# Moving three small VectorE operations of a differential attention to GpSimd, or folding them away

**Profiler page.** One profiled execution on the slowest core, in us unless ns is written; L12 is line 12 of the kernel. 1 busy time (PEld: TensorE's weight loads), 2 busy tenths in 40 slices (PEclk: granted clock), 3 DMA queues, 4 the chain that ended last, 5 costly groups with the idle time before them and its releaser, 6 DMA issues. The chain is left out here.

```text
span 2763.2 us, 41405 instructions
## 1 busy us (share of the span) xinstructions
PE 2383.0 (86%) x13696; PEld 1874.0 (68%) x13696; DVE 1932.3 (70%) x4419; ACT 1372.6 (50%) x3717; POOL 439.3 (16%) x378
## 2 busy tenths in 40 slices
PE   7997999979999999999897879777777765999998
PEld 5665566657778777777686658655555544888887
DVE  3665488865756575657556768867777875788887
ACT  4664488854544454445411143267777773333332
POOL 2442200020000000000000000046666661000000
PEclk9998999989999999999998989888888876999999
DMA  4001087821100110011231000100000003222222
GB/s 147 11 11 62 15 153 150 152 57 35 34 11 23 34 34 11 23 34 34 102 85 39 0 1 1 51 5 5 4 4 4 8 1 141 73 62 73 69 65 58
DMA packets 67405, 130.21 MB, mean 47 GB/s; under 512 B 9944, under 2 KB 23256, under 8 KB 65880
## 3 DMA queue, kind: packets, MB, share of 16 engines
q1 hardware_dynamic: 67296, 128.81, 17.5%
HBM read 119.54 MB, written 2.69 MB: 44 GB/s over the span
## 5 line engine op out<-in xcount | busy, mean ns | idle before, releaser
L2179 POOL TENSOR_TENSOR l3a_pr<-l3a_pr,w_l3a_mask 128x1024 f32<-128x1024 f32 x32 | 78.0, 2438 | 1203.8 <-ACT l3a_pr L2226 1203.8
L2226 ACT ACTIVATE l3a_pr<-psum,l3a_nm 128x128 f32<-128x128 f32 (+1 forms) x512 | 207.4, 430 | 110.5 <-DVE l3a_nm L2334 110.5
L1135 ACT ACTIVATE l1a_pr<-psum,l1a_nb,l1a_rq 128x128 f32<-128x128 f32 (+1 forms) x256 | 127.4, 510 | 79.6 <-DVE l1a_nb L1221 71.7
L2334 DVE TENSOR_REDUCE l3a_nm<-psum 128x2 f32<-128x256 f32 (+1 forms) x256 | 124.6, 549 | 50.6 <-PE psum L2058 50.1
L2580 PE MATMUL psum<-l3f_x_hi,l3f_w_hi 128*128 128x512 f32 x384 | 151.5, 394 | 1.7 <-DVE l3f_w_lo L2666 1.7
L2630 ACT ACTIVATE l3f_sg<-psum 128x512 f32<-128x512 f32 x96 | 57.4, 598 | 192.0 <-PE psum L2582 192.0
L2581 PE MATMUL psum<-l3f_x_lo,l3f_w_hi 128*128 128x512 f32 x384 | 151.3, 394 | 0.0
L2582 PE MATMUL psum<-l3f_x_hi,l3f_w_lo 128*128 128x512 f32 x384 | 149.9, 390 | 0.0
L113 DVE TENSOR_TENSOR x_sb<-psum,x_sb 128x512 f32 (+2 forms) x44 | 36.6, 832 | 142.7 <-PE psum L1074 104.9
L2189 POOL TENSOR_TENSOR l3a_pr<-l3a_pr,l3a_ratio 128x256 f32<-128x256 f32 (+1 forms) x128 | 103.5, 830 | 171.5 <-DVE l3a_ratio L2343 171.5
L2001 PE MATMUL psum<-xT,w_l3a_q 128*128 (+1 forms) x256 | 82.7, 481 | 50.5 <-DVE l3a_raw L2373 49.5
(11 more groups left out here) (439 smaller groups left out, 7053.7 us busy)
## 6 DMA issues: line engine op xcount, KB each, us to landing
l0f_cbuf<-l0f_c_rows SPq DMA_DIRECT2D x128, 256.0 KB, 5.2
l1a_kT<-l1a_o_dram SPq DMA_DIRECT2D x64, 256.0 KB, 2.8
l3f_cbuf<-l3f_c_rows SPq DMA_DIRECT2D x64, 192.0 KB, 3.0
w_l3f_all<-l3f_all_dram SPq DMA_DIRECT2D x1, 9216.0 KB, 25.6
w_l1f_all<-l1f_c_rows SPq DMA_DIRECT2D x32, 256.0 KB, 3.2
l3f_cbuf<-l3f_c_rows SPq DMA_DIRECT2D x64, 128.0 KB, 2.9
w_l0f_w<-l0f_w_dram SPq DMA_DIRECT2D x2, 2048.0 KB, 10.3
l3f_cbuf<-l3f_c_rows SPq DMA_DIRECT2D x64, 64.0 KB, 2.6
```

The source lines that it names most:

```text
L1135: last = nc.scalar.activation(pr[:, n % 2, i, s], S[n % 2][:, i, s], ACT.Exp, bias=nb[:, n % 2, t, i:i + 1], scale=rq[:, t, 2 * n + i:2 * ...
L2226: last = nc.scalar.activation(pr[:, r, a, g, k], S[:, g, k], ACT.Exp, bias=nm[:, i % 2, g, t:t + 1], accum_out=sums[:, r, a, g, t:t + 1])
L2334: last = nc.vector.tensor_reduce(nm[:, i % 2, 2 * pair:2 * pair + 2, t], S[:, 2 * pair:2 * pair + 2, t * P:t * P + (t + 1) * P], AX.X, ALU ...
```

**Starting point.**

| what | us |
|---|---|
| time, median of 3 runs (lowest to highest) | 2765.11 (2759.39 to 2766.74) |
| the profiled execution's own time | 2765.03 |
| its span in the profile | 2763.2 |
| PE, DVE, ACT, POOL busy over the span | 2383.0, 1932.3, 1372.6, 439.3 |
| L2305, once for each of 8 sequences: first and last start | 1803.7, 2217.5 |
| L2196, once for each of 8 sequences: first and last start | 1893.3, 2298.9 |

**Task.**

```python
        q = _rope((x @ Wq).reshape(b, s, H, 2 * D))
        k = _rope((x @ Wk).reshape(b, s, KVH, 2 * D))
        v = (x @ Wv).reshape(b, s, KVH, D)
        ...
        energy = jnp.einsum('bqhad,bkhad->bahqk', qd, kd)
        energy = jnp.where(causal, NEG, energy)
        scores = jax.nn.softmax(energy / np.sqrt(D), axis=-1)
        lam = (jnp.exp(jnp.sum(lq1 * lk1, -1)) - jnp.exp(jnp.sum(lq2 * lk2, -1)) + LAM_INIT)[None, :, None, None]
        diff = scores[:, 0] - lam * scores[:, 1]
        diff = jnp.where(causal, NEG, diff)
        diff = jax.nn.softmax(diff, axis=-1)
        att = jnp.einsum('bhqv,bvhd->bqhd', diff, v)
        att = att * jax.lax.rsqrt(jnp.mean(att * att, axis=-1, keepdims=True) + EPS) * rms_w
        att = att * (1.0 - LAM_INIT)
        return att.reshape(b, s, E) @ Wo
```

**Modification.** Three operations leave VectorE. The product of the second maxima and the reciprocal sums (`nb2`) is made by GpSimd in `second_bias`: for an even step behind the difference of the following odd step, for an odd step behind the next mask. The sum of the two halves of the rotated keys (`kr`) is made by GpSimd in `add_keys`, behind the difference of step 5, for all sequences but the first. The scaled epsilon of the output norm is no longer added by an operation of its own: the extra column of the values holds the root of EPS * HD instead of 1, and the sum of squares runs over 17 columns instead of 16.

```diff
--- before.py
+++ after.py
@@ -1947,6 +1947,7 @@
         masked = sem("masked")
         scaled = sem("scaled")
         dif_ready = sem("dif_ready")
+        nm2_ready = sem("nm2_ready")
         nb_ready = sem("nb_ready")
         p_ready = sem("p_ready")
         pt_ps = sem("pt_ps")
@@ -2195,17 +2196,37 @@
                     pool.wait_ge(on_raw, b * R + R)
                     nc.gpsimd.tensor_tensor(osq[:, :, :, :], raw[:, :, :, :], raw[:, :, :, :], ALU.mult).then_inc(osq_ready, 1)
 
-                for i in range(NU):
-                    if i % 2 == 0:
-                        mask(0, i // 2)
-                    difference(0, i)
-                with pool.Fori(0, B - 1) as b:
+                def second_bias(b, i):
+                    r, heads = i // 2, part(i)
+                    pool.wait_ge(nm2_ready, b * NU + i + 1)
+                    nc.gpsimd.tensor_tensor(nb2[:, r, heads, :], nm2[:, r, heads, :], rec[:, r, 0, heads, :], ALU.mult).then_inc(nb_ready, 1)
+
+                def add_keys(b):
+                    pool.wait_ge(piece_out, b * NQ + 7)
+                    pool.wait_ge(s_ps, 2 * (b * NU + NU))
+                    nc.gpsimd.tensor_tensor(kr[:, :, :], k1[:, :, 0, :], k1[:, :, 1, :], ALU.add).then_inc(k_ready, 1)
+
+                def sequence(b, opening=False, more=True):
                     for i in range(NU):
                         if i % 2 == 0:
-                            mask(b + 1, i // 2)
-                        difference(b + 1, i)
-                        if i == 2:
-                            squares(b)
+                            mask(b, i // 2)
+                            if i > 0:
+                                second_bias(b, i - 1)
+                            elif not opening:
+                                second_bias(b - 1, NU - 1)
+                        difference(b, i)
+                        if i == 5 and more:
+                            add_keys(b)
+                        if i % 2 == 1:
+                            second_bias(b, i - 1)
+                        if i == 2 and not opening:
+                            squares(b - 1)
+
+                sequence(0, opening=True)
+                with pool.Fori(0, B - 2) as b:
+                    sequence(b + 1)
+                sequence(B - 1, more=False)
+                second_bias(B - 1, NU - 1)
                 squares(B - 1)
 
             @block.scalar
@@ -2284,7 +2305,7 @@
                 dve.wait_ge(set_up, 3)
                 nc.vector.tensor_scalar(nlam[:, :], nlam[:, :], -LAM_INIT, None, ALU.add)
                 nc.vector.tensor_scalar(gain[:, :], w["rms"], (1.0 - LAM_INIT) * float(HD) ** 0.5, None, ALU.mult).then_inc(set_up, 1)
-                nc.vector.memset(va[:, :, :, HD:HD + 1], 1.0)
+                nc.vector.memset(va[:, :, :, HD:HD + 1], float(EPS * HD) ** 0.5)
                 nc.vector.memset(va[:, :, :, HD + 1:VW], 0.0).then_inc(set_up, 1)
                 dve.wait_ge(set_up, 5)
                 nc.vector.tensor_scalar(wo[:, :, :], w["o"], gain[:, :], None, ALU.mult).then_inc(set_up, 1)
@@ -2300,8 +2321,8 @@
                 def values_in():
                     nc.vector.tensor_copy(va[:, :, :, 0:HD], OB[:, 0:TT * G * HD].rearrange("p (t g e) -> p t g e", t=TT, g=G)).then_inc(piece_out, 1)
 
-                def add_keys(count):
-                    dve.wait_ge(piece_out, count)
+                def add_first_keys():
+                    dve.wait_ge(piece_out, 3)
                     nc.vector.tensor_tensor(kr[:, :, :], k1[:, :, 0, :], k1[:, :, 1, :], ALU.add).then_inc(k_ready, 1)
 
                 def piece_in(b, i, more):
@@ -2348,8 +2369,7 @@
                     dve.wait_ge(dif_ready, s + 1)
                     for t in range(TT):
                         last = nc.vector.tensor_reduce(nm2[:, r, heads, t], pr[:, r, 0, heads, t * P:t * P + (t + 1) * P], AX.X, ALU.max, negate=True)
-                    st.do(last)
-                    nc.vector.tensor_tensor(nb2[:, r, heads, :], nm2[:, r, heads, :], rec[:, r, 0, heads, :], ALU.mult).then_inc(nb_ready, 1)
+                    last.then_inc(nm2_ready, 1)
 
                 def out_of_psum(b, i, opening):
                     s = b * NU + i - 4
@@ -2377,8 +2397,7 @@
 
                 def norm_1(b):
                     dve.wait_ge(osq_ready, b + 1)
-                    st.do(nc.vector.tensor_reduce(by_head(vv[:, :]), osq[:, :, :, 0:HD], AX.X, ALU.add))
-                    st.do(nc.vector.scalar_tensor_tensor(by_head(vv[:, :]), osq[:, :, :, HD], EPS * HD, by_head(vv[:, :]), ALU.mult, ALU.add))
+                    st.do(nc.vector.tensor_reduce(by_head(vv[:, :]), osq[:, :, :, :], AX.X, ALU.add))
 
                 def norm_2(b):
                     st.do(nc.vector.tensor_scalar(rs.bitcast(I32), vv[:, :].bitcast(I32), -0.5, MAGIC, ALU.mult, ALU.add))
@@ -2398,8 +2417,6 @@
                     for i in range(NU):
                         if not closing:
                             maxima(b, i)
-                            if i == 7 and more:
-                                add_keys(b * NQ + 7)
                         if live(i, 3, opening, closing):
                             second_maxima(b, i)
                         if i % 2 == 0 and live(i, 1, opening, closing):
@@ -2436,7 +2453,7 @@
                 rotate_queries(1, PT[1])
                 dve.wait_ge(piece_ps, 5)
                 rotate_queries(2, OT)
-                add_keys(3)
+                add_first_keys()
                 st.begin(0)
                 sequence(0, opening=True)
                 st.pad()
@@ -2458,7 +2475,7 @@
 
 
 
-L3A_STEPS = 4 * 2 + 8 + 2 + NEWTON_STEPS + LN_STEPS
+L3A_STEPS = 4 * 2 + 1 + NEWTON_STEPS + LN_STEPS
 
 
 
```

**Forecast.** The prediction took the loop over one set of score banks, with VectorE's work between maxima, as the bound. 5.7 us a sequence, 45 over eight, less some 5, made 40 us: 2725 us, range 2708 to 2747.

**Outcome.** The kernel now needs 1.7% less time.

| | before | after |
|---|---|---|
| time, median (lowest to highest), us | 2764.76 (2759.39 to 2766.74) | 2716.46 (2712.49 to 2717.61) |
| span of the profiled execution, us | 2763.2 | 2710.7 |
| VectorE busy over the span, us | 1932.3 | 1880.1 |
| GpSimd busy over the span, us | 439.3 | 456.8 |
| first to last step's first exponential in the stage, us | 469.5 (1807.0 to 2276.5) | 423.5 (1800.6 to 2224.2) |

The changed kernel takes 0.9827 of the time before (95% interval 0.9812 to 0.9843), 48.3 us less. In the two profiles the stage itself is 46.0 us shorter; the other 6.4 us by which the spans differ arose ahead of the stage, in code that is the same, and behind it both kernels take 487 us.

What follows compares the result with a forecast made beforehand.

Steps and rivals of the forecast that it cites:

- What bounds the stage: Loop over one set of score banks, no engine full; ScalarE waits for VectorE's maxima about 13.5 us a sequence.
- Step 7: Key sum and stalled product hold back the copy TensorE waits on; about 2.8 us a sequence come off the loop.
- Step 3: Stalled small product on VectorE in this step of each sequence; moving it gives about 1.0 us.
- Step 1: Stalled small product on VectorE in this step of each sequence; moving it gives about 0.7 us.
- Step 5, the epsilon: VectorE's epsilon operation in step 5 of each sequence; folding it away gives about 1.2 us.
- The 5 us deducted for GpSimd and for the first and last sequences: Some 5 us taken off the stage's 45 us gain for the end sequences and GpSimd's added work, an estimated 3 us.
- the forecast's strongest case for a slower kernel: Even-step product queued on GpSimd delays the second exponential 1 to 2 us every other step; about 2780 us; slower 0.04.
- the 59.1 us that the forecast went by: Length of a sequence in the stage, from which the change takes nearly 8 us of VectorE's work.
- 5.7 were forecast: Gain in us a sequence from steps 1, 3, 5 and 7 together; 45 us over eight sequences.
- the 40 forecast: Total gain in us: 45 over eight sequences, less some 5 for the end sequences and GpSimd.

**Why the forecast of 2725 us held, and which of its steps did not.**

**The main cause.** Most of the 48.3 us come from VectorE standing far less behind GpSimd's long instructions inside the loop of scores, maxima and exponentials. The kernel with only the small product moved gained 27.8 us of the stage, with only the key sum moved 20.5 us, with only the epsilon folded away 2.1 us; the change as a whole gained 46.0 us of the stage. The product is 0.16 us of work but had a mean of 0.56 us. Putting a second, unused product back on VectorE in the changed kernel cost 23.6 us; a reduction over the same four columns at the same place cost 3.1 us. So it isn't the count of instructions on VectorE but the wait of one kind of them. A timeline of the kernel with the second product shows the wait itself: an added product began 0.43 us after a GpSimd sum of 1.80 us, took 1.40 us and ended 0.03 us behind it.

For the key sum the wait is read from the traces, and no run separates it from the work. In the kernel before it took 0.68 us where GpSimd was idle and 2.11 us in step 7, where it began at 2094.54, 0.24 us into GpSimd's sum, and ended 0.55 us behind it. The small product of that step began at 2097.61, in GpSimd's mask, took 1.26 us and ended with it:

```profile
2094.30 1.80 POOL L2192 TENSOR_TENSOR l3a_pr<-l3a_pr 128x768 f32<-128x768 f32 x1
2096.06 2.79 POOL L2179 TENSOR_TENSOR l3a_pr<-l3a_pr,w_l3a_mask 128x1024 f32<-128x1024 f32 x1
```

The Trainium skill, page "SBUF — State Buffer", section "SBUF: two separate sides", says that VectorE and GpSimd share one pair of ports, which an instruction of VectorE in a two-port mode, or with two SBUF inputs against one of GpSimd that reads SBUF, or the one of GpSimd holds alone from its start to its end. The traces agree: the product (two SBUF inputs) waited to the end of GpSimd's sum, and the reduction (one input) took 157 to 159 ns in all of its 64 places. So these two engines held each other up where no semaphore made them meet.

**What bounds the stage: right.** The forecast named the loop over one set of score banks, with VectorE's other work between two maxima inside it. ScalarE's wait for the maxima fell from 54.6 to 34.7 us in 240, and no engine got full: the busiest in the changed kernel, ScalarE, has 48 of 60 us. VectorE's time does not count one for one, though: the 64 added reductions are 10.1 us of work and cost 3.1 us.

**Step 7: right in kind, too small.** The forecast took 2.8 us off for the key sum and the stalled product ahead of the copy on which TensorE waited. The step went from 11.55 to 7.18 us on average, 4.4 us. In the sequences whose projections stayed slow it was 3.5 to 3.6 us, so 0.7 us of the miss is in the key sum and the stalled product themselves. For the rest, the forecast had read the wait of 5.18 us but not what came behind it: in the kernel before, TensorE's granted clock had a mean of 0.72 in the 5.1 us in which it ran nothing, and the eight projections that followed ran at 0.50 (1.2 GHz) and took 3.78 us. In the changed kernel it ran nothing for 1.3 us, the clock stayed at 1.00 and the same projections took 1.99 us, in the fifth to seventh sequence, where step 7 took 6.36 us; in the third and fourth they took 3.6 us, and step 7 took 7.99. The stretches by engine, of the kernel before and of the changed one (length, PE busy and so on, granted clock behind POOL):

```profile
2094.00:2099.10 5.10, 0.00 (x0) 0.00 (x0) 5.05 (x7) 4.12 (x19) 4.77 (x3) 0.72 0.00 0
2099.10:2102.90 3.80, 3.76 (x12) 2.58 (x12) 0.00 (x0) 1.67 (x4) 0.00 (x0) 0.50 0.00 0
```

```profile
2062.90:2064.20 1.30, 0.03 (x1) 0.00 (x0) 1.26 (x4) 1.30 (x9) 1.30 (x1) 1.00 0.00 0
2064.20:2066.20 2.00, 1.98 (x12) 1.49 (x12) 0.00 (x0) 2.00 (x10) 2.00 (x4) 1.00 0.00 0
```

Of 29 such groups of eight in the stage 12 took over 3 us before and 7 after.

**Step 3: right, a little small.** 1.0 us was forecast for the stalled product there; the step went from 8.53 to 7.09 us, in the kernel with only the product moved too.

**Step 1: wrong.** 0.7 us was forecast and 0.1 came. VectorE reaches the last copy of the layer norm earlier now, while GpSimd is in its mask instead of behind it, and that copy of four columns takes 1.53 us instead of 0.17. The wait moved from one small instruction to another. That is seen in the traces of both kernels; a run without this copy's wait was not made.

**Step 5, the epsilon: wrong.** 1.2 us a sequence, nearly 10 us in all, was forecast. Alone the fold gave 2.1 us of the stage (ratio 0.999), and put back into the changed kernel the operation cost 3.4 us of the stage, 4.2 by the medians. The operation had 1.8 us on VectorE, but when it was taken out alone, TensorE's projection of step 5 fell into a stretch at 1.2 GHz, 3.73 us instead of 1.95, and most was given back. In the changed kernel steps 5 and 7 must be read together: where step 7 is the shorter, step 5 takes 7.7 to 7.8 us, and where step 7 takes 7.99, step 5 takes 6.1 to 6.2, so that the two make 14.1 to 14.2 us in each of these sequences, against 19.2 to 19.3 before. Which of the two steps gets the credit depends on where the slow stretch falls.

**What was left out and deducted.** Steps 0, 2 and 6 each gained 0.2 to 0.3 us, which the forecast didn't count; step 4 lost 0.5 us. The 5 us deducted for GpSimd and for the first and last sequences: the first sequence gained 1.5 us and the last 1.9 instead of 6.8, so this was too little for them; but GpSimd cost nothing that can be seen, since ScalarE waited for the product 3.3 us in the whole stage after and 5.7 before. So the forecast's strongest case for a slower kernel, a product that comes too late in GpSimd's queue (about 2780 us), did not come true: the product takes 0.20 us, and VectorE's had waited for the same GpSimd instruction.

**The sum.** A sequence in the middle takes 61.5 us in the kernel before; the 59.1 us that the forecast went by are a mean with the shorter first ones in it. It gained 6.8 us where 5.7 were forecast: step 7 gave 1.6 us more, step 3 and the uncounted steps 1.1 more together, and steps 1, 4 and 5 (0.7 us shorter on average) 1.6 less. Eight times 6.8 are 54 us, the two ends take 10 of them back and the second sequence gives 2, which makes the 46.0 us of the stage against the 40 forecast. So terms that were 2.7 us too small and others that were 1.6 us too large partly cancelled, and the 5 us too little taken off for the ends cancelled more: that the total came within 9 us owes something to luck.

**Open.** The product and the key sum gave 27.8 and 20.5 us alone, 48.3 together, but 42.6 in the kernel that has both and the epsilon's operation. By the medians it is 46.8 alone and 42.7 together, 4.1 us less. Which step loses them was not isolated; the lengths of steps 4, 5 and 7 vary with where TensorE's slow stretch falls. What sets that place from one sequence to the next was not isolated either.

**What to carry to other kernels.**

A small instruction whose time in the trace varies tenfold (0.16 to 1.50 us for one of four columns) is waiting, not working: look at what the other engine runs as it starts and ends, and price it by where its wait falls in the loop. Moved to the engine on which it waited, which had slack, it cost only its own 0.2 us here, but the next instruction of the same kind may take over the wait. Before counting a gain on VectorE, see whether the TensorE work behind it ran at the full granted clock in both cases: here it made one step of the loop 1.6 us shorter or longer, and took back most of another step's gain.

**What the runs showed of the hardware that was not expected.**

- The copy of four columns from one SBUF tile to another stands behind GpSimd as well: 0.17 us when GpSimd's mask had just ended, 1.52 us when it began 0.9 us into a mask of 2.36 us and ended with it. The Trainium skill, page "SBUF — State Buffer", section "SBUF: two separate sides", counts a copy of fp32 within SBUF among the instructions that use both ports; the trace agrees by these two numbers.
- The wait goes both ways. In the kernel before, GpSimd's six masks that began while VectorE was in the key sum took 2.79 to 2.80 us; the others took 2.34 to 2.38. Over all 32 masks the mean went from 2438 to 2361 ns.
- Products with one operand in PSUM did not wait: those of the output norm took 0.19 to 0.20 us in the kernel before, between 2089.57 and 2091.58, while GpSimd was in its scaling from 2089.16 to 2090.77 and in its sum from 2090.85 on.
- TensorE's eight projections take 1.89 to 1.99 us at a granted clock of 1.00 and 3.73 to 3.78 us at 0.50, in the middle of a busy stage; groups in which the clock changed lie in between, as one of 2.54 us.
